# First layer's experts: down products in high and low halves, gated products in place in PSUM

**Trace summary.** How to read it: one execution, slowest core, us unless ns; L and a number is a source line. 1 busy time by engine, 2 the same in 40 slices (tenths; PEclk the granted TensorE clock), 3 DMA queues, 4 the chain that set the end, 5 groups by cost and what they waited for, 6 DMA issues and landing times.

```text
span 200.3 us, 4166 instructions; the slowest of 8 cores (197.7 to 200.3 us)
## 1 busy us (share of the span) xinstructions
PE 184.4 (92%) x1362; PEld 164.8 (82%) x1362; DVE 156.2 (78%) x398; ACT 113.1 (56%) x392; POOL 110.5 (55%) x123
## 2 busy tenths in 40 slices
PE   7999999689989799999999979999999999989890
PEld 7756755476979799999988979999999998878780
DVE  0477999944577376998668899999999977778864
ACT  2279879785852344443423966887788666117020
POOL 3336889720765259549705277677767783025222
PEclk9999999966999999999999999999999999999998
DMA  6975899991000189999505666898800000000001
GB/s 162 230 222 135 186 295 355 326 349 45 0 5 0 20 231 322 340 323 282 173 0 160 171 248 230 255 306 259 268 2 3 2 0 5 0 0 3 0 0 52
DMA packets 18133, 29.87 MB, mean 149 GB/s; under 512 B 2720, under 2 KB 7104, under 8 KB 18112
## 3 DMA queue, kind: packets, MB, share of 16 engines
q1 hardware_dynamic: 18112, 29.60, 48.5%
HBM read 29.31 MB, written 0.29 MB: 148 GB/s over the span
## 4 chain that ended last, share of the span: by engine, by line
PE 72%; DVE 15%; POOL 5%; issue 4%; ACT 2%; POOLq 0%; DVEq 0%
PE scores L104 21%; PE scores L93 6%; PE bank L1441 6%; PE bank L1032 5%; PE scores L1958 4%; PE bank L342 4%; PE scores L512 3%; POOL ln_rstd L188 3%; PE bank L1431 3%; PE scores L1412 3%; DVE a_negmax L434 2%; PE scores L1032 2%; DVE ln_stats L140 2%; DVE X L160 2%; PE bank L1421 2%
## 5 line engine op out<-in xcount | busy, mean ns | idle before, releaser
L1206 POOL TENSOR_TENSOR a_w_lo<-a_w_full,a_w_hi 128x512 fp32r<-128x512 f32 x16 | 21.2, 1327 | 6.8 <-ACT a_w_hi L1196 6.8
L427 ACT ACTIVATE a_probs<-scores,a_negmax 128x128 f32<-128x128 f32 x64 | 22.5, 384 | 3.7 <-DVE a_negmax L434 3.7
L875 POOL TENSOR_TENSOR m_w_lo<-m_w_raw,m_w_hi 128x1024 fp32r<-128x1024 f32 x8 | 19.0, 2378 | 6.7 <-ACT m_w_hi L867 5.7
L407 POOL TENSOR_TENSOR a_scaled<-a_probs,a_factor 128x1024 f32<-128x1024 f32 (+1 forms) x8 | 16.6, 2076 | 7.1 <-DVE a_factor L476 6.8
L1278 POOL TENSOR_TENSOR a_normed<-a_probs,a_recip 128x256 f32<-128x256 f32 x16 | 11.4, 709 | 16.4 <-DVE a_recip L1339 16.3
L188 POOL TENSOR_TENSOR ln_rstd<-ln_var_eps,minus_half 128x1 f32<-128x1 f32 x12 | 6.5, 550 | 25.1 <-DVE ln_var_eps L148 25.1
L1299 ACT ACTIVATE a_probs<-scores,a_negmax 128x128 f32<-128x128 f32 x32 | 11.5, 363 | 14.1 <-DVE a_negmax L1328 14.1
L916 ACT ACTIVATE m_act_g<-scores 128x256 f32<-128x256 f32 x16 | 6.1, 383 | 18.4 <-PE scores L104 15.4
L1958 PE MATMUL scores<-ones 128*128 128x128 f32 x106 | 14.8, 294 | 1.1 <-DVE sign L2105 1.1
L1958 PEld LDWEIGHTS scores<-ones 128*128 128x128 f32 x106 | 14.1, 210 | 1.2 <-DVE sign L2105 1.1
L1214 POOL TENSOR_TENSOR a_wv_lo<-a_wv_full,a_wv_hi 128x256 fp32r<-128x256 f32 x16 | 14.4, 899 | 0.0
(11 more groups left out here) (258 smaller groups left out, 602.8 us busy)
## 6 DMA issues: line engine op xcount, KB each, us to landing
a_w_raw<-in_a_w SPq DMA_DIRECT2D x10, 512.0 KB, 5.3
m_w_raw<-in_m_w SPq DMA_DIRECT2D x8, 512.0 KB, 15.1
a_w_more<-in_a_w SPq DMA_DIRECT2D x6, 512.0 KB, 6.0
a_o_raw<-in_a_wo SPq DMA_DIRECT2D x10, 256.0 KB, 4.0
c_toep<-c_rows_dram SPq DMA_DIRECT2D x1, 2048.0 KB, 13.2
m_w_down<-in_m_down SPq DMA_DIRECT2D x8, 256.0 KB, 14.0
a_wv_raw<-in_a_wv SPq DMA_DIRECT2D x4, 512.0 KB, 7.4
a_wv_more<-in_a_wv SPq DMA_DIRECT2D x4, 512.0 KB, 7.5
```

What stands on the lines that cost most here:

```text
L407: nc.gpsimd.tensor_tensor(scaled[:, u % 2, 0:n, :], probs[:, u % 3, 0:n, :], factor[:, u % 2, 0:n].unsqueeze(2).broadcast_to([P, n, T]), A ...
L427: nc.scalar.activation(probs[:, k % 3, r, :], s_all[k % 2][:, r * T:(r + 1) * T], ACT.Exp, bias=negmax[:, k % 2, r:r + 1], accum_out=sums[ ...
L875: nc.gpsimd.tensor_tensor(w_lo[:, e % RING, :, :], w_raw[:, e, :, :], w_hi[:, e % RING, :, :].bitcast(F32), ALU.subtract).then_inc(wlo_don ...
L1206: nc.gpsimd.tensor_tensor(w_lo[:, h % RING, :, :], w_full[:, h % 2, :, :], w_hi[:, h % RING, :, :].bitcast(F32), ALU.subtract).then_inc(wl ...
```

**Timings so far.**

| | before |
|---|---|
| time, median of 3 runs | 203.24 us (201.72 to 224.19) |
| profiled execution, its own time | 202.08 us |
| its span, slowest core | 200.3 us (cores 197.7 to 200.3) |
| granted TensorE clock of that core | 0.979 of 2.4 GHz |
| TensorE busy | 184.4 us, 92% |
| VectorE busy | 156.2 us, 78% |
| ScalarE busy | 113.1 us, 56% |
| GpSimd busy | 110.5 us, 55% |

**Task.**

```python
# x: 16 x 128 x 256, float32; E = 8 experts, hidden H = 256
router_input = x * rsqrt(mean(square(x), -1) + 1e-6) * F ** -0.5 * router_scale
logits = einsum('gsd,de->gse', router_input, router_logits)
probs = softmax(logits);  choices = the 2 largest of logits
weights = probs / sum(indicator * probs)
gate_out = ragged_dot(sorted_xs, w_gate)          # per expert 256 -> 2 x 256
activation = gelu(gate_out[:, 0, :]) * gate_out[:, 1, :]
expert_outputs = ragged_dot(activation, linear) * per_expert_scale    # 256 -> 256
out = sum over the 2 choices of expert_outputs * combine_weights
x = layernorm(x + out)
```

**Patch.** Down weights and gated products are each split into a float32r high and low half, and a down product becomes three float32r products for each float32 product of before. The gated product stays in the up half of its PSUM bank; ScalarE copies it rounded to `hid_hi`, and VectorE subtracts that to get `hid_lo`. ScalarE and GpSimd make the halves of the down weights: those of experts 0 to 2 ahead of the stage, the others within it. Several router tiles move from SBUF to PSUM bank 7. The ring of hidden tiles goes from 3 experts to 2, the squares of the norm go into `acc`, and the router's small loads share the semaphore of x.

```diff
+    GRING, HRING, DRING = 3, 2, 3
...
     small = {n: m.sb(f"m0_{n}", [P, B, E]) for n in
-             ("product", "logit", "tie", "order", "first", "rest", "tie2", "order2", "second", "chosen", "less", "exp",
-              "picked", "share", "weight")}
-    sm = {n: ap[:, :, :] for n, ap in small.items()}
-    top = {n: m.sb(f"m0_{n}", [P, B]) for n in ("max1", "rank1", "max2", "rank2", "total", "inverse")}
+             ("logit", "order", "rest", "order2", "second", "less", "exp", "picked", "weight")}
+    in_bank = {n: bank[7][:, i * B * E:(i + 1) * B * E].rearrange("p (b e) -> p b e", b=B) for i, n in
+               enumerate(("product", "tie", "first", "tie2", "chosen", "share"))}
+    sm = {**{n: ap[:, :, :] for n, ap in small.items()}, **in_bank}
+    top = {n: bank[7][:, 256 + i * B:256 + (i + 1) * B] for i, n in
+           enumerate(("max1", "rank1", "max2", "rank2", "inverse"))}
+    top["total"] = m.sb("m0_total", [P, B])
...
-    hid = m.sb("m0_hid", [P, HRING, HT, BT])
+    hid_hi = m.sb("m0_hid_hi", [P, HRING, HT, BT], F32R)
+    hid_lo = m.sb("m0_hid_lo", [P, HRING, HT, BT], F32R)
+    down_hi = m.sb("m0_down_hi", [P, DRING, HT, D], F32R)
+    down_lo = m.sb("m0_down_lo", [P, DRING, HT, D], F32R)
...
+    DOWN_HIGH = {6: 3, 8: 4, 10: 5, 12: 6, 14: 7}
+
+    def down_high(act, e):
+        act.wait_ge(down_in[e // 4], 64)
+        if e >= DRING:
+            act.wait_ge(down_done, B * (e - DRING + 1))
+        nc.scalar.activation(down_hi[:, e % DRING, :, :], w_down[:, e, :, :], ACT.Copy).then_inc(dhi_done, 1)
+
+    def down_low(pool, e):
+
+        pool.wait_ge(dhi_done, e + 1)
+        if e >= DRING:
+            pool.wait_ge(down_done, B * (e - DRING + 1))
+        nc.gpsimd.tensor_tensor(down_lo[:, e % DRING, :, :], w_down[:, e, :, :], down_hi[:, e % DRING, :, :].bitcast(F32),
+                                ALU.subtract).then_inc(dlo_done, 1)
...
-            nc.scalar.activation(square[:, b, :], X[:, b, :], ACT.Square, accum_out=power[:, b:b + 1]).then_inc(power_done, 1)
+            nc.scalar.activation(acc[:, b, :], X[:, b, :], ACT.Square, accum_out=power[:, b:b + 1]).then_inc(power_done, 1)
...
     def act(act, u):
 
         e, ht = divmod(u, HT)
         act.wait_ge(gated, u + 1)
         if u >= 2:
-            act.wait_ge(hid_done, u - 1)
+            act.wait_ge(mult_done, u - 1)
         nc.scalar.activation(act_g[:, u % 2, :], gate_ps[u % GRING][:, 0:BT], ACT.Gelu_apprx_tanh).then_inc(gelu_done, 1)
         if u in HIGH:
             w_high(act, HIGH[u])
+        if u in DOWN_HIGH:
+            down_high(act, DOWN_HIGH[u])
+
+    def act_hid(act, u):
+
+        e, ht = divmod(u, HT)
+        act.wait_ge(mult_done, u + 1)
+        if e >= HRING:
+            act.wait_ge(down_done, B * (e - HRING + 1))
+        nc.scalar.activation(hid_hi[:, e % HRING, ht, :], gate_ps[u % GRING][:, BT:2 * BT], ACT.Copy).then_inc(hid_hi_done, 1)
...
-        if e >= HRING:
-            dve.wait_ge(down_done, B * (e - HRING + 1))
-        nc.vector.tensor_tensor(hid[:, e % HRING, ht, :], act_g[:, u % 2, :], gate_ps[u % GRING][:, BT:2 * BT], ALU.mult)\
-            .then_inc(hid_done, 1)
+        up = gate_ps[u % GRING][:, BT:2 * BT]
+        nc.vector.tensor_tensor(up, act_g[:, u % 2, :], up, ALU.mult).then_inc(mult_done, 1)
         if u == 1:
             dve_first(dve)
         if u == 2:
@@ -997,6 +1028,15 @@
             weigh_choices(dve)
         if ht == HT - 1 and 2 <= e < E - 1:
             accumulate(dve, e - 2)
+
+    def dve_hid(dve, u):
+
+        e, ht = divmod(u, HT)
+        dve.wait_ge(hid_hi_done, u + 1)
+        if e >= HRING:
+            dve.wait_ge(down_done, B * (e - HRING + 1))
+        nc.vector.tensor_tensor(hid_lo[:, e % HRING, ht, :], gate_ps[u % GRING][:, BT:2 * BT],
+                                hid_hi[:, e % HRING, ht, :].bitcast(F32), ALU.subtract).then_inc(hid_done, 1)
...
-            pe.wait_ge(down_in[e // 4], 64)
+            pe.wait_ge(dlo_done, e + 1)
             pe.wait_ge(hid_done, e * HT + HT)
             for b in range(B):
                 if e >= 2:
                     pe.wait_ge(acc_done, (e - 2) * B + b + 1)
-                for ht in range(HT):
-                    last = nc.tensor.matmul(out_ps[e % 2][b][:, 0:D], hid[:, e % HRING, ht, tokens(b)],
-                                            w_down[:, e, ht, :], start=(ht == 0), stop=(ht == HT - 1))
-                last.then_inc(down_done, 1)
+                halves(nc, out_ps[e % 2][b][:, 0:D],
+                       [lambda ht: hid_hi[:, e % HRING, ht, tokens(b)], lambda ht: hid_lo[:, e % HRING, ht, tokens(b)]],
+                       [lambda ht: down_hi[:, e % DRING, ht, :], lambda ht: down_lo[:, e % DRING, ht, :]], HT)\
+                    .then_inc(down_done, 1)
...
             ln["pool"](pool, LN_CONV0, 0)
+            mo["down_low"](pool, 0)
             ln["pool"](pool, LN_CONV0, 1)
+            mo["down_low"](pool, 1)
             mo["pool_power"](pool)
+            mo["down_low"](pool, 2)
             mo["pool_low"](pool, 3)
             mo["pool_exp"](pool)
             for e in range(4, E0):
                 mo["pool_low"](pool, e)
+                if e >= 5:
+                    mo["down_low"](pool, e - 2)
                 if e == E0 - 2:
                     a1["w_low"](pool, 0)
                     a1["wv_low"](pool, 0)
             for h in range(1, 3):
                 a1["w_low"](pool, h)
                 a1["wv_low"](pool, h)
+                mo["down_low"](pool, E0 - 3 + h)
...
+            for e in range(3):
+                mo["down_high"](act, e)
             nc.scalar.preload_act_table_set(GELU)
...
                 mo["act"](act, u)
                 if u - 2 in a1_early:
                     a1["w_high"](act, a1_early[u - 2])
+                mo["act_hid"](act, u)
...
                 if u in a1_early:
                     a1["w_multiply"](dve, a1_early[u])
+                mo["dve_hid"](dve, u)```
```

More of the change, by code:

```diff
@@ L638, in dve_add @@
         dve.wait_ge(multiplied, b + 1)
-        dve.wait_ge(env["X_in"], 16)
+        dve.wait_ge(env["X_in"], 80)
         nc.vector.tensor_tensor(X[:, b, :], X[:, b, :], out_ps[b][:, 0:D], ALU.add).then_inc(added, 1)
@@ L795, in moe0 @@
     RING = 3
-    GRING, HRING = 3, 3
+    GRING, HRING, DRING = 3, 2, 3
     with ExitStack() as weights:
@@ L816, in moe0 @@
     r_hi, r_lo = r_halves[:, :, 0, :], r_halves[:, :, 1, :]
-    square = m.sb("m0_square", [P, B, D])
     power = m.sb("m0_power", [P, B])
@@ L831, in moe0 @@
     lg_ps = bank[5]
-    const_in = m.sem("m0_const_in")
     w_in = [m.sem(f"m0_w_in{e}") for e in range(E)]
@@ L844, in moe0 @@
     gelu_done = m.sem("m0_gelu_done")
+    mult_done = m.sem("m0_mult_done")
+    hid_hi_done = m.sem("m0_hid_hi_done")
     hid_done = m.sem("m0_hid_done")
+    dhi_done = m.sem("m0_dhi_done")
+    dlo_done = m.sem("m0_dlo_done")
     down_done = m.sem("m0_down_done")
@@ L849, in sync_router @@
     def sync_router(sp):
[L850 to L853, removed]
+        sp.dma_start(r_raw[:, :, :], inp["m0_router"].rearrange("(k p) e -> p k e", p=P)).then_inc(env["X_in"], 16)
+        sp.dma_start(r_scale[:, :], inp["m0_router_scale"]).then_inc(env["X_in"], 16)
+        sp.dma_start(per_expert[:, :], inp["m0_per_expert"].partition_broadcast(P)).then_inc(env["X_in"], 16)
+        sp.dma_start(rank[:, :], inp["m0_rank"].partition_broadcast(P)).then_inc(env["X_in"], 16)
     def sync(sp, e):
@@ L878, in dve_router @@
     def dve_router(dve):
-        dve.wait_ge(const_in, 64)
+        dve.wait_ge(env["X_in"], 80)
         for dt in range(DT):
@@ L928, in wide @@
     def wide(name):
-        return top[name][:, :].unsqueeze(2).broadcast_to([P, B, E])
+        return top[name].unsqueeze(2).broadcast_to([P, B, E])
     def expert_row(ap):
@@ L942, in dve_first @@
                         x_rstd[:, :].unsqueeze(2).broadcast_to([P, B, E]), ALU.mult))
-        chained(dve, nc.vector.tensor_reduce(top["max1"][:, :], sm["logit"], AX_X, ALU.max))
+        chained(dve, nc.vector.tensor_reduce(top["max1"], sm["logit"], AX_X, ALU.max))
         chained(dve, tt(sm["less"], sm["logit"], wide("max1"), ALU.subtract))
@@ L946, in dve_first @@
         chained(dve, tt(sm["order"], sm["tie"], expert_row(rank), ALU.mult))
-        chained(dve, nc.vector.tensor_reduce(top["rank1"][:, :], sm["order"], AX_X, ALU.max))
+        chained(dve, nc.vector.tensor_reduce(top["rank1"], sm["order"], AX_X, ALU.max))
         chained(dve, tt(sm["first"], sm["order"], wide("rank1"), ALU.is_equal))
@@ L955, in choose_second @@
                                                     sm["logit"].rearrange("p b e -> p (b e)"), ALU.mult, ALU.add))
-        chained(dve, nc.vector.tensor_reduce(top["max2"][:, :], sm["rest"], AX_X, ALU.max))
+        chained(dve, nc.vector.tensor_reduce(top["max2"], sm["rest"], AX_X, ALU.max))
         chained(dve, tt(sm["tie2"], sm["rest"], wide("max2"), ALU.is_equal))
```

(8 more changed lines are left out.)

**After the run.** Run time went up by 3.7%.

| | before | after |
|---|---|---|
| time, median | 202.95 us (5 runs) | 210.53 us (5 runs) |
| ratio to before, 95% interval | | 1.0369 (1.0322 to 1.0417) |
| spans of the 8 cores | 197.7 to 200.3 us | 206.3 to 208.7 us |
| granted TensorE clock of the cores | 0.979 to 0.997 | 0.960 to 0.979 |
| first normalisation ahead of the experts to the first one behind them, core 0 | 42.36 us | 50.03 us |

The ratio leaves out one execution of five before and two of five after, which ran in a slower state (218.9 to 224.2 us). On the 202.5 us that the kernel before took beside the experiments, the ratio is 7.5 us, and the last line of the table has all of it: 7.7 us are lost between two points of the trace that stand right ahead of and right behind the expert stage.

A forecast was written before the change was run, and what follows sets the result against it. TensorE was taken to bound the expert stage; 3.5 to 5.5 us lost to late banks against 2.9 us gained on down products gave 0.5 to 2.5 us slower, 1.5 taken: 204.8 us, range 200.4 to 208.8.

The forecast's parts named there:

- The gain on the down products: Expert stage, TensorE: twelve half products take 1.37 us per expert instead of 1.73; 2.9 us gained over eight experts.
- The normalisations: Ahead of the experts: GpSimd's first two down subtractions hold them by up to 1.3 us each; chance one in four.
- VectorE in the stage: Unit pairs with code products cost VectorE 5.5 to 6 us against TensorE's 4.1; 3.5 to 5.5 us lost over three.
- The product of 2.52 us: VectorE in the expert stage: a code product beside GpSimd took 2.52 us before; the change would not help these.
- a longer chance of a hold: GpSimd's eight more subtractions of 1.33 us lengthen the chances of a hold; no time given.
- The place of the new subtraction: Behind the code products on VectorE, units 7, 9 and 11: their banks come free 2.5 to 4 us later.
- The router's operands in PSUM: Router work on VectorE, no longer held beside GpSimd: about 4.4 us of VectorE time given back.

**Why the prediction was wrong.**

Forecast were 204.8 us, in a range to 208.8; measured were 210.5 us. The direction was right, the size was not.

**The cause.** GpSimd's new subtractions, which make the low halves of the down weights, hold up VectorE instructions on which TensorE waits, and in the changed kernel TensorE's clock drops behind two of these waits. With the first two subtractions put behind the normalisations, the kernel took 1.0205 of the time before in place of 1.0369: 3.3 us. With the five within the stage cut to 8 columns on top of that, it took 1.0052: 3.1 us more. That is 6.4 of the 7.5 us lost. The last 1.1 us (0.5 to 1.6 by the interval) is what the rest of the change costs net of its gain: 16 copies on ScalarE, 16 subtractions on VectorE, the shorter ring of hidden tiles, and the shorter down products. It was not split further by a run; the trace of that last run still has TensorE waits of 1.08, 0.24 and 1.25 us in the stage.

**The gain on the down products: right.** Forecast were 1.37 us for an expert's twelve half products instead of 1.73; measured were 1.42. Over eight experts that is 2.5 us instead of 2.9.

**The normalisations: the step that failed first.** The prediction saw that GpSimd's first two down subtractions might hold them by up to 1.3 us each, gave it one chance in four and kept it out of its sum. It came on all eight cores: 1.34 us instead of 0.41, so 0.93 each, on the path. In the trace before, all twelve normalisations take 0.41 us, but no GpSimd subtraction ran beside any of them, so those rows could not say that they were safe. The order of GpSimd's list hinted at the answer: in the layer norm before this one it waits for each normalisation and only then subtracts.

**The clock: in no term of the sum.** The two holds lengthened TensorE's pause ahead of the stage from 1.2 us to 2.8, and after it the granted clock was 0.50, so 1.2 GHz, for over 2 us. The six filler products, which only keep TensorE busy, and the first 24 gate products took 4.9 us instead of 3.6. Holds of 1.9 us cost 3.3 us in time, and 3.3 us came back when they were taken away. The same happened in the stage, where after 2.1 us without work twelve products took 2.70 us instead of 1.39 and the next twelve 1.90 instead of 1.42.

**VectorE in the stage: the mechanism right, the term mis-sized.** The prediction had the products of codes by scales, which VectorE makes after units 7, 9 and 11, hold the banks back. It put them at 2 to 3 us a head and the loss, ahead of the gain on the down products, at 3.5 to 5.5 us. The stage lost 4.2 us net (7.5 less 3.3), so 6.7 us ahead of the gain of 2.5. The code products took 4.2 us for the first head (2.82 and 1.48, overlapping a little), then 2.1 and 2.8; in the kernel before they took 2.9, 2.1 and 2.6. So the new holds are nearly all in the first head. The product of 2.52 us that the prediction built on had its successor at 0.41 us, since GpSimd was idle by then; the change fills that gap with a down subtraction, and the successor takes 1.48. This one head makes the wait of 2.12 us ahead of unit 10 and, with the clock that drops behind it (1.8 us on the slowest core, from the two sets of twelve products above), most of the stage's loss; the waits ahead of unit 14 are only 0.75 us. The prediction called GpSimd's added work a longer chance of a hold and gave it no time; with the five subtractions cut it was 3.1 us.

**The shorter ring: in no term either.** The ring of hidden tiles went from three experts to two. In the trace the copy of unit 14 therefore waits for the down products of expert 5, and TensorE then stands idle for 1.25 us ahead of the last expert's down products, on all cores. No run put the third tile back, so what it costs in time stays open.

**The place of the new subtraction: less than thought.** The prediction blamed its place behind the code products. Put ahead of them, the time moved by 0.6 us in the changed kernel, within the intervals, and not at all with the normalisations freed (1.0199 against 1.0205). The wait ahead of unit 10 and its clock drop did go, but the products of later units then stood behind the code products, and TensorE waited 2.4 us ahead of the last unit.

**The router's operands in PSUM: right, and worth nothing.** The held comparison and share fell from 2.3 and 2.4 us to under 0.2, yet the kernel before with this edit alone took 1.0019 (0.9988 to 1.0051).

**What to carry to other kernels.**

Before giving GpSimd a new pass over SBUF, list the VectorE instructions that can run beside it and read only SBUF, and ask of each who waits for it. Here a hold lasted until GpSimd's instruction ended, so making the held one smaller took off its own work and not the hold. Putting one operand in PSUM frees an instruction from the hold, and is worth doing only for one that something waits for.

Where TensorE is the bound, give the clock behind a new wait of 2 us or more a term of its own, with a chance: 1.9 us of holds cost 3.3 us here, and a wait of 2.12 us cost 1.25 us of clock on six cores and nothing on two. Where a change also shortens a ring of tiles, ask which instruction has to wait for its tile now.

**What the runs showed of the hardware.**

- A product of 16 columns with both inputs in SBUF took 1.28 us beside a GpSimd subtraction of 1.26 us, and one of 2 x 16 columns took 0.18 us with GpSimd idle. Behind a gate subtraction of 2.40 us the product of 2 x 16 columns took 2.32 us and that of 512 columns 2.82, each 2.14 us more than its free time (0.18 and 0.68): the hold didn't depend on the size of the held instruction.
- A `tensor_scalar` of 256 columns with one tensor input in SBUF and its two scalars there too took 1.34 us when it started 0.07 us after a GpSimd subtraction, and 0.41 us otherwise. The page "SBUF — State Buffer" of the Trainium skill, section "Who interferes with whom", names this operation among those that can enter a mode that takes the port pair shared with GpSimd; the trace agrees on the hold. At 0.41 us for 256 columns it ran no faster than a product with an input in PSUM (0.42), though.
- Subtractions and products of 256 columns with one input in PSUM kept their 0.42 us beside GpSimd all through the stage, and a comparison of 16 columns that took 2.33 us beside GpSimd took 0.17 with one input in PSUM.
- Two VectorE instructions in a row were held in turn: GpSimd's next subtraction got in between them (2.82 and 1.48 us, where 0.68 and 0.41 are free).
- In the changed kernel TensorE was granted 1.2 GHz for over 2 us after 2.8 us and after 2.1 us without work, on all eight cores; the waits of 0.75 and 1.25 us behind them cost no clock. The length of the wait alone doesn't decide: with the normalisations freed, 2.12 us lowered the clock on six cores and left it full on two, and with the new subtraction ahead of the code products 2.4 us left it full on all eight.
